# Post-norm attention layer on eight cores: P scaled on VectorE, V stationary in P V, a later transpose of x2, five loads in flight

## The edit

P is multiplied by the reciprocal of its row sums on VectorE, in place in `pr`, before it is transposed (`scale_p`, one operation a head). P V takes V as its stationary operand (64 columns, one head) and the transposed P as the moving one (128 columns), so that its output stands transposed in PSUM; the two heads of a pair write partitions 0 to 63 and 64 to 127. ScalarE copies the two banks to `aoT`. The tile `ao`, its normalisation and its transposes are gone. The transposes of x2 stand behind the scores instead of ahead of P V, those of the first two quarters of P behind the last two projections. `pr` has four buffers and not three. In the beginning five loads are in flight and not three; the biases are loaded from GpSimd's queue, which also casts four more chunks.

```diff
-NP = 3
+NP = 4
...
             def load_chunk(i):
-                if i >= 3:
-                    e.wait_ge(s_raw[home(i - 3)], landed(i - 3))
+                if i >= 5:
+                    e.wait_ge(s_raw[home(i - 5)], landed(i - 5))
...
@@ attend (TensorE)
-                        for hh in range(4):
-                            h = 4 * j + hh
-                            o = sh[b][:, (h % 8) * 64:(h % 8) * 64 + 64]
-                            if not first(w):
-                                e.matmul(o, pT[:, n % NT, 2 * hh, :],
-                                         v_sb[:, (w - 1) % 8, h * 64:h * 64 + 64],
-                                         start=True, stop=False)
-                            t = e.matmul(o, pT[:, n % NT, 2 * hh + 1, :],
-                                         v_sb[:, w % 8, h * 64:h * 64 + 64],
-                                         start=first(w), stop=True)
+                        for hp in range(2):
+                            cols = slice((2 * (j % 2) + hp) * W, (2 * (j % 2) + hp + 1) * W)
+                            for kc in range(1 if first(w) else 0, 2):
+                                for r in range(2):
+                                    h = 4 * j + 2 * hp + r
+                                    t = e.matmul(sh[b][64 * r:64 * r + 64, cols],
+                                                 v_sb[:, (w - 1 + kc) % 8, h * 64:h * 64 + 64],
+                                                 pT[:, n % NT, 2 * (2 * hp + r) + kc, :],
+                                                 start=(kc == 0 or first(w)), stop=(kc == 1))
...
@@ transpose_p (TensorE)
-                        e.wait_ge(s_e, 4 * n + c // 2 + 1)
+                        e.wait_ge(s_sc, 4 * n + c // 2 + 1)
...
-            def transpose_ao(w):
-                bank = free_bank(("AT", w))[:].bitcast(BF16)
-                for half in range(2):
-                    e.wait_ge(s_ao, 2 * w + half + 1)
-                    for c in range(4 * half, 4 * half + 4):
-                        t = e.transpose(bank[:, c * W:(c + 1) * W], ao[:, c * W:(c + 1) * W], ident[:])
...
             def out_proj(w):
-                e.wait_ge(s_da, nth["AT", w])
+                e.wait_ge(s_ao, 2 * w + 2)
...
@@ main loop (TensorE)
                 fold(s, 1)
-                if 2 <= s <= NW + 1:
-                    transpose_x2(s - 2)
                 project(s, 2, 3)
                 if 1 <= s <= NW:
                     attend(s - 1)
...
                     scores(s, 2)
                     scores(s, 3)
-                    transpose_p(s, 0)
-                    transpose_p(s, 1)
-                if 1 <= s <= NW:
-                    transpose_ao(s - 1)
-                project(s, 4, 6)
+                if 2 <= s <= NW + 1:
+                    transpose_x2(s - 2)
...
+                project(s, 4, 6)
+                if s < NW:
+                    transpose_p(s, 0)
+                    transpose_p(s, 1)
                 fold(s, 4)
...
@@ ScalarE
             def evict_ao(w):
-                g = ("AT", w)
-                e.wait_ge(s_dense, number[g] + 1)
                 if w >= 1:
                     e.wait_ge(s_dense, number["WO", w - 1, 1] + 1)
-                e.copy(aoT[:].rearrange("p c f -> p (c f)"), dn[number[g] % 4][:].bitcast(BF16)
-                       ).then_inc(s_da, 1)
+                for b in range(2):
+                    e.wait_ge(s_av, 2 * w + b + 1)
+                    e.copy(aoT[:, 4 * b:4 * b + 4, :].rearrange("p c f -> p (c f)"), sh[b][:]
+                           ).then_inc(s_ao, 1)
...
@@ main loop (ScalarE)
                     exps(s, 0)
+                evict(s, 2, 3)
+                if 1 <= s <= NW:
+                    evict_ao(s - 1)
+                if s < NW:
+                    exps(s, 1)
+                evict(s, 3, 4)
                 if 2 <= s <= NW + 1:
                     evict_x2(s - 2)
                 if s < NW:
-                    exps(s, 1)
-                evict(s, 2, 4)
-                if s < NW:
-                    evict_p(s, 0)
-                if 1 <= s <= NW:
-                    evict_ao(s - 1)
-                if s < NW:
                     exps(s, 2)
                 evict(s, 4, 6)
                 if s < NW:
+                    evict_p(s, 0)
                     exps(s, 3)
...
@@ VectorE
-            def normalise(w):
-                e.wait_ge(s_e, H * (w + 1))
-                e.reciprocal(out=rec[:, w % 2, :], in_=sums[:, w % 2, :]).then_inc(s_rec, 1)
...
-                    e.tensor_tensor(
-                        out=ao[:, b * 512:(b + 1) * 512].rearrange("p (h f) -> p h f", h=8),
-                        in0=sh[b][:].rearrange("p (h f) -> p h f", h=8),
-                        in1=rec[:, w % 2, b * 8:(b + 1) * 8].unsqueeze(2).broadcast_to([128, 8, 64]),
-                        op=ALU.mult).then_inc(s_ao, 1)
+            def scale_p(w, half):
+
+                e.wait_ge(s_e, H * w + 8 * half + 8)
+                hs = slice(8 * half, 8 * half + 8)
+                e.reciprocal(out=rec[:, w % 2, hs], in_=sums[:, w % 2, hs]).then_inc(s_rec, 1)
+                e.wait_ge(s_rec, 2 * w + half + 1)
+                for h in range(8 * half, 8 * half + 8):
+                    p = pr[:, (4 * w + h // 4) % NP, 256 * (h % 4):256 * (h % 4) + 256]
+                    e.tensor_scalar(out=p, in0=p, scalar1=rec[:, w % 2, h:h + 1], scalar2=None,
+                                    op0=ALU.mult).then_inc(s_sc, 1)
...
@@ main loop (VectorE)
                 if s < NW:
                     mask_max(s, 2)
-                    evict_p(s, 1)
+                    scale_p(s, 0)
                     mask_max(s, 3)
...
                 evict(s, 4, 6)
+                if s < NW:
+                    evict_p(s, 1)
                 fold(s, 4)
                 for w in ffn_of(s):
                     add_and_stats(1, w, "WF", s_y2p)
+                if s < NW:
+                    scale_p(s, 1)
                 fold(s, 5)
```

More of the change, by code:

```diff
@@ L83, in build_program @@
     pT = S("pT", [128, NT, NCH, W], BF16)
-    ao = S("ao", [128, D], BF16)
     aoT = S("aoT", [128, NCH, W], BF16)
@@ L141, in build_program @@
     s_rec = sem("s_rec")
+    s_sc = sem("s_sc")
     s_ao = sem("s_ao")
@@ L185, in wait_cast @@
     def wait_cast(e, i):
-        if i >= 32:
-            e.wait_ge(s_cp, i - 31)
+        if i >= 28:
+            e.wait_ge(s_cp, i - 27)
         else:
@@ L254, in build_program @@
         count_fold(s, 1)
-        if 2 <= s <= NW + 1:
-            count(("XT", s - 2), "ACT")
         for g in qkv_groups(s, 2, 3):
@@ L262, in build_program @@
         count_fold(s, 3)
+        if 2 <= s <= NW + 1:
+            count(("XT", s - 2), "ACT")
+        if s == 1:
+            count(("B", 0), "DVE")
+            count(("B", 1), "DVE")
+        for g in qkv_groups(s, 4, 6):
+            count_qkv(g)
         if s < NW:
@@ L265, in build_program @@
             count(("PT", s, 1), "DVE")
-        if 1 <= s <= NW:
-            count(("AT", s - 1), "ACT")
-        for g in qkv_groups(s, 4, 6):
-            count_qkv(g)
         count_fold(s, 4)
@@ L274, in build_program @@
         count_fold(s, 5)
-        if s == 1:
-            count(("B", 0), "DVE")
-            count(("B", 1), "DVE")
         if 1 <= s <= NW:
@@ L299, in _ @@
                 load_chunk(i)
-                if i == 9:
-                    for src, dst in [(bq_h, bqc), (bk_h, bkc), (bv_h, bvc)]:
-                        e.dma_start(out=dst[:], in_=src[:, :]).then_inc(s_bias, 16)
             def load_wf(c):
@@ L480, in transpose_x2 @@
                     t = e.transpose(bank[:, c * W:(c + 1) * W], x2b[:, c * W:(c + 1) * W], ident[:])
-                t.then_inc(s_dense, 1)
-            def transpose_ao(w):
-                bank = free_bank(("AT", w))[:].bitcast(BF16)
-                for half in range(2):
-                    e.wait_ge(s_ao, 2 * w + half + 1)
-                    for c in range(4 * half, 4 * half + 4):
-                        t = e.transpose(bank[:, c * W:(c + 1) * W], ao[:, c * W:(c + 1) * W], ident[:])
                 t.then_inc(s_dense, 1)
@@ L572, in _ @@
                         t.then_inc(s_dense, 1)
+                project(s, 4, 6)
+                if s < NW:
+                    transpose_p(s, 0)
+                    transpose_p(s, 1)
+                fold(s, 4)
+                for w in ffn_of(s):
+                    ffn(w)
+                fold(s, 5)
                 if 1 <= s <= NW:
@@ L646, in exps @@
                 if j == 0 and w >= 2:
-                    e.wait_ge(s_rec, w - 1)
+                    e.wait_ge(s_rec, 2 * (w - 1))
                 for hh in range(4):
@@ L679, in first_norm @@
                              scale=rstd[:, 0, w % 2, :]).then_inc(s_x2b, 1)
-            for i in range(1, 32, 2):
-                if i == 29:
-                    evict_first(2)
+            for i in range(1, 28, 2):
                 e.wait_ge(s_raw[home(i)], landed(i))
@@ L689, in _ @@
```

(28 more changed lines are left out.)

## What the kernel has to compute

```python
q = x @ Wq + bq; k = x @ Wk + bk; v = x @ Wv + bv
# per head and window of 128: keys of this window and of the one before
dots = einsum('bwie,bwje->bwij', bq, bk) * d ** (-0.5)     # masked: causal
attn = softmax(dots)
out = einsum('bwij,bwje->bwie', attn, bv)
a = out @ Wo + bo
x2 = layernorm(x + a)
y = x2 @ W.T + b + (x2 @ V_r) @ C.T
result = layernorm(x2 + y)
```

## The kernel as it stood

| | before |
|---|---|
| median of 3 runs | 1564.06 us (1563.22 to 1565.3) |
| the profiled execution | 1562.88 us, span 1561.3 us |
| TensorE busy | 1465.6 us, 94% |
| VectorE busy | 1059.0 us, 68% |
| ScalarE busy | 1049.5 us, 67% |
| GpSimd busy | 464.2 us, 30% |
| weight loads of TensorE, beside its matmuls | 771.1 us, 49% |

### Profiler output for the unedited kernel

One profiled execution on the slowest core, in us unless ns is written; L12 is line 12 of the kernel. 1 busy time (PEld: TensorE's weight loads), 2 busy tenths in 40 slices (PEclk: granted clock), 3 DMA queues, 4 the chain that ended last, 5 costly groups with the idle time before them and its releaser, 6 DMA issues.

```text
span 1561.3 us, 39015 instructions; the slowest of 8 cores (1554.6 to 1561.3 us)
## 1 busy us (share of the span) xinstructions
PE 1465.6 (94%) x11360; PEld 771.1 (49%) x11360; DVE 1059.0 (68%) x3364; ACT 1049.5 (67%) x2961; POOL 464.2 (30%) x332
## 2 busy tenths in 40 slices
PE   5899999999999999999999999999999999999775
PEld 2344555545555555554554555555455555555442
DVE  3366776776766777677666767767767667766773
ACT  3465667667766766766776676676677667667772
POOL 0041323323322332332332233233233223323332
PEclk9999999999999999999999999999999999999897
DMA  8881212221221221222122122122212212211111
GB/s 244 257 222 58 69 43 60 69 59 45 69 69 35 69 69 45 59 69 59 45 69 68 35 69 68 45 59 69 60 45 68 69 35 69 62 39 46 42 42 54
DMA packets 34428, 110.39 MB, mean 71 GB/s; under 512 B 4208, under 2 KB 4208, under 8 KB 34224
## 3 DMA queue, kind: packets, MB, share of 16 engines
q1 hardware_dynamic: 25920, 92.82, 18.9%
q0 software_dynamic: 8304, 15.08, 5.3%
HBM read 89.40 MB, written 33.55 MB: 79 GB/s over the span
## 4 chain that ended last, share of the span: by engine, by line
PE 79%; ACT 9%; issue 5%; DMA 4%; DVE 1%; ACTq 0%; SPq 0%; DVEq 0%; POOLq 0%
PE dn L498 14%; PE dn L507 14%; PE dn L358 13%; PE dn L372 12%; PE dn L365 9%; ACT x2b L678 5%; PE dn L472 4%; PE sh L438 4%; PE dn L480 3%; PE dn L488 2%; PE sh L460 2%; PE sh L457 2%; DMA wt<-xt 1%; ACT nmr L669 1%; ACT lnv L663 1%
## 5 line engine op out<-in xcount | busy, mean ns | idle before, releaser
L653 ACT ACTIVATE pr<-ms,mneg 128x256 bf16<-128x256 f32 (+1 forms) x1024 | 506.4, 499 | 0.0
L790 DVE CUSTOM_DVE_ANT_0 ms<-sh,mask 128x256 f32<-128x256 f32 (+1 forms) x1024 | 362.0, 415 | 0.0
L945 POOL TENSOR_SCALAR res<-res,rstd,nmr 128x1024 f32<-128x1024 f32 x64 | 76.5, 1195 | 751.9 <-ACT nmr L669 740.4
L818 DVE SCALAR_TENSOR_TENSOR res<-dn,res 128x512 f32<-128x512 f32 x256 | 176.8, 692 | 157.8 <-PE dn L498 138.1
L507 PE MATMUL dn<-wo,aoT 128*128 128x512 bf16 x1024 | 231.5, 379 | 1.4 <-ACT aoT L615 1.4
L358 PE MATMUL dn<-xT,wq 128*128 128x512 bf16 x960 | 230.1, 383 | 1.8 <-ACT xT L685 1.8
L365 PE MATMUL dn<-xT,wk 128*128 128x512 bf16 x960 | 227.0, 379 | 0.0
L498 PE MATMUL dn<-wt,x2T 128*128 128x512 bf16 x976 | 224.7, 384 | 2.2 <-DVE wt L776 2.2
L372 PE MATMUL dn<-wv,xT 128*128 128x512 bf16 x960 | 222.1, 379 | 0.0
L663 ACT ACTIVATE lnv<-mv,eps_c 128x1 f32<-128x1 f32 x128 | 37.6, 294 | 253.4 <-DVE mv L827 249.3
L653 ACT ACTIVATION_READ_ACCUMULATOR pr<-ms,mneg 128x1 f32 x1024 | 197.4, 193 | 0.0
(11 more groups left out here) (99 smaller groups left out, 1726.4 us busy)
## 6 DMA issues: line engine op xcount, KB each, us to landing
res<-x SPq DMA_DIRECT2D x64, 512.0 KB, 5.6
out<-res SPq DMA_DIRECT2D x64, 512.0 KB, 3.4
xT<-xt POOLq DMA_DIRECT2D x56, 256.0 KB, 4.8
wt<-Wo SPq DMA_DIRECT2D x8, 512.0 KB, 5.9
wt<-xt SPq DMA_DIRECT2D x7, 512.0 KB, 5.8
wt<-Wq SPq DMA_DIRECT2D x5, 512.0 KB, 7.0
wo<-Wk SPq DMA_DIRECT2D x4, 512.0 KB, 5.1
wt<-Wk SPq DMA_DIRECT2D x4, 512.0 KB, 5.3
```

Source lines behind the costliest of these rows:

```text
L653: e.activation(pr[:, n % NP, 256 * hh + lo:256 * hh + 256], ms[:, i % NM, lo:2 * W], AF.Exp, bias=mneg[:, w % 2, h:h + 1], scale=-1.0, acc ...
L790: e.tensor_tensor_reduce(out=ms[:, i % NM, lo:2 * W], in0=quad_banks(j)[hh % 2][:, at + lo:at + 2 * W], in1=mask[:, lo:2 * W], scale=-0.12 ...
L818: e.scalar_tensor_tensor(out=y[:, hs], in0=dn[number[g] % 4][:], scalar=1.0, in1=y[:, hs], op0=ALU.mult, op1=ALU.add).then_inc(s_dd, 1)
```

## Forecast, written ahead of the run

TensorE was taken to bound the steady stretch. From 1564 us: minus 33 (attention output transposes), minus 42 (x2b wait), plus 3 (P V), plus 5 (new waits), minus 2 (opening) gave 1495 us, range 1473 to 1530.

## On the chip

Change in run time: +5.1%.

The changed kernel took 1644.01 us (median; 1643.05 to 1645.56), against 1564.68 us of the kernel before in the same comparison: a ratio of 1.0509 (95% interval 1.0491 to 1.0527). It is 79 us slower.

A forecast was written before the change was run, and what follows sets the result against it.

The forecast's parts named there:

- The step that failed: VectorE: by its idle share it can bear 3 us more a window; new waits for its scaled P: plus 5 us.
- TensorE as the bound on both sides: Steady stretch: TensorE busy 1170.09 of 1200 us, so matmul time and matmul waits removed both reach the end.
- The wait for x2b: x2 transposes on TensorE: set behind the scores they should not wait; 42 us of 55.0 us counted back.
- The transposes of the attention output: TensorE: removing these eight transposes a window returns 32 to 39 us over 64 windows, taken as 33.
- the two halves side by side: P V on TensorE: a pair's two heads may run together at the old price, plus 3 us for loads.
- the 30 us net: TensorE: 33 us returned by the removed attention output transposes, against plus 3 us for P V.
- A price of 76 ns a pass: P V on TensorE: without side by side halves, 32 passes take 2.4 us instead of 1.06, plus 86 us.
- The opening: Loads in the first 20 us: closing the gap from 226 to 271 GB/s returns at most 3 us, taken as 2.
- The rival: P V halves not side by side, plus 86 us, and transposes waiting for VectorE's scaling: about 1590 us; slower given 0.05.

## Looking back

### Why the prediction was wrong

The prediction was 1495 us, 69 us faster; the kernel became 79 us slower, 1644 us.

**The main cause: the sixteen multiplications of P on VectorE.** Without them (and the reciprocals), and with everything else of the change in place, the kernel took 1521.85 us; with them it takes 1644.01 us. They cost 122 us. That it is mainly their time in VectorE's queue, and not that someone waits for scaled P, is shown from the other side: sixteen such multiplications a window on a scratch tile that nobody reads, added to the old kernel with only the x2 transposes moved, made it 102.9 us slower (1548.35 to 1651.26 us). In the changed kernel itself TensorE waits for scaled P for 6.7 us in all. The other 19 us of the 122 were not isolated; the end of the span, below, has some of them.

**The step that failed: that VectorE, by its idle share, can bear 3 us more a window, with 5 us in all for new waits.** The size of the addition was about right: between 200 and 1400 us VectorE is busy 940.24 us in 49.8 windows, 18.9 us a window, against 844.13 in 52.3, 16.1 us, which is 2.7 us more. The reading of the idle share was wrong. VectorE takes its work in order, and its idle time lies in fixed places: of 356 us in the kernel before, 326 lie in front of instructions that wait for TensorE, 119 of them for a layer's matmuls, 124 for projections and 64 for P V. The multiplications of the second half stand ahead of the first layer's sums and of the next window's maxima, with hardly any idle time between; what they take moves the next window's first maxima back, from 3.67 us after their scores to 5.60, and with them P V, the exponentials, the copies of the attention output and the fourth quarter of the scores. The cost isn't proportional to the work either: the multiplications cut to 2 columns raise VectorE's busy time from 971.8 to 1126.8 us and cost 43 us; the step from there to full width, to 1232.6 us, costs 79 us. Some slack may have been used up first. The trace shows a second reason: at full width one multiplication in nearly every second half stands still beside a GpSimd operation, 61 times for 0.77 us each or 47 us in all, where the kernel with 2 columns has 6 such stops and 4 us. They lie just ahead of the maxima. No run moved that operation, so what they cost by themselves is not shown.

**The end of the span.** In the last full stages there are no projections, and TensorE has time. There the first matmuls of the dense layer lie as far apart as in the long stretch:

```profile
1542.15 4.82 PE dn L485 x16
...
1566.06 4.81 PE dn L485 x16
...
1587.35 0.21 DVE rec L785
...
1587.66 0.30 DVE pr L789
...
1588.09 1.86 PE dn L467 x16
...
1589.96 4.81 PE dn L485 x16
```

These lines are of the chain that ended last in the changed kernel: 23.9 us a stage. In the kernel before, the same lines lie 18.6 us apart:

```profile
1476.01 3.47 PE dn L498 x16
...
1494.55 3.54 PE dn L498 x16
...
1513.19 3.45 PE dn L498 x16
```

Of the 5.3 us between them, about 2 us is the clock of TensorE, granted at 0.71 from 1560 to 1610 us: the sixteen matmuls take 4.81 us there and not 3.5, and the sixteen transposes of P (L467) that lie on this chain 1.86 us and not the 1.06 of a stage in the long stretch. That leaves some 3 us a stage. Stages with six projection groups (24.1 us) and stages with none (23.9 us) take almost the same time in the changed kernel. The reading is that a loop through VectorE and ScalarE sets its pace, and no longer TensorE's work, where the prediction had TensorE as the bound on both sides; by it, what the change took off TensorE didn't show.

Here, unlike in the long stretch, the chain does run over the scaled P: the reciprocals (L785), a multiplication (L789), the transposes. The last five distances between output projections show what that and the clock may be worth. The multiplications that nobody waits for made them 100.4 us and not 89.3 (11 us more, at a clock of 0.80 between 1548 and 1612 us); in the changed kernel they are 108.4 us, and 92.9 without any scaling (15.5 us more). No run separates the two. Of the 6.7 us of waits for scaled P, 3.4 lie between 1560 and 1610 us.

**The wait for x2b: the wait went, its time mostly did not.** The transposes of x2 waited for x2b, the tile that they read, for 55.0 us in the kernel before, and the prediction counted 42 us of it back. With the x2 transposes moved and nothing else, that wait fell to 5.0 us and the kernel got 16.8 us faster. In a full stage 0.30 us came back (22.96 to 22.66 us) of about 0.56 us; 0.41 us a stage appeared between the transposes of P, most of it at one that now takes a PSUM bank which ScalarE has emptied only 0.25 us before. In the last stages P V waits for maxima instead, 14.0 us.

**The transposes of the attention output and P V.** Removing the transposes was put at 33 us, the two halves side by side at plus 3 us for P V. By the starts of the matmuls these transposes held TensorE for 0.44 us a stage, 28 us over 64. The rest of the change, without any scaling, gave 42 us. By the starts of the output projections the opening has 6.5 us of that and the first 58 distances 38.7 us, of which the x2 move alone gives 17.5; the last five distances lose 4.7 us. The other 21 us of the long stretch were not separated: fewer transposes, the new P V, the new order and the normalisation that this run doesn't do all lie in them. So the 30 us net are not confirmed. The side by side is: the starts of P V's matmuls are 29 ns apart at the median, with 128 columns moving in the changed kernel as with 64 before, and P V takes 1.19 us of TensorE a window by its starts, where it took 0.92; in the kernel without scaling, where it waits less, it takes 1.03. Over 64 windows that is 7 to 17 us more, where 3 was predicted. A price of 76 ns a pass, which the prediction named as the way to a slower kernel, did not occur. The Trainium skill, page "TensorE: Matmul & The Clock Gate", Part 3 on packing small matmuls, says that matmuls in different column groups of the array run at the same time; by that rule the trace agrees, with 29 ns a start.

**The opening.** Five loads in flight moved 302 GB/s between 40 and 60 us and not 271, and the first output projection began 5.4 us earlier on the slowest core, about 2 us earlier at the median of the eight; the prediction had 2 us. It took 271 GB/s for what the loads could reach, which was too low. The biases and four casts moved in the same part, so the number of loads is argued and not isolated.

**The rival.** The prediction's strongest way to a slower kernel was P V's halves one after the other, 86 us more, with the transposes of P waiting for VectorE's scaling about as long as the x2 transposes had waited, for a time of about 1590 us. Its own terms give about 1615 us (1564 - 33 + 86 - 2). It saw VectorE's scaling as a cost, but as a wait of the transposes, which came to 6.7 us, and put most of the loss on P V.

### What to carry to other kernels

Idle time of an in-order engine is no reserve until it is clear where in the queue it lies. Before work is added, follow the queue from the place of the addition to the next instruction that another engine waits for; if no idle time lies between, the addition moves that instruction by nearly its full length (here the maxima moved by 1.93 us for multiplications of 2.44 us). When a new wait heads the list, check that its releaser isn't itself late: here the largest row, 56.7 us, fell to 6.4 us by taking work off a third engine, and reordering its own releaser gained nothing. Here a normalisation of two passes of 0.69 us a window on the way out was exchanged for sixteen small operations on the way in, about 4 us a window, to save 0.44 us of transposes.

### What the runs showed of the hardware

- A multiplication of 128 by 256 bf16 values in SBUF by a column of scalars took 197 ns from start to start on VectorE, and one of 128 by 2 took 131 ns. Two thirds of the price don't depend on the width, so narrower operations save little. The Trainium skill, page "VectorE: DVE Perf Modes", section "The TRN2 errata", says that operations with a source in SBUF pay a fixed extra latency each, and gives 58 cycles plus the columns by the mode's factor at 0.96 GHz, which would be an estimate of 61 ns for 2 columns; it adds that this row is too low for a single operation. The fixed part is there in this trace, and larger than the row's; the measurement decides.
- Beside GpSimd's scaling of a 128 by 1024 float32 tile, one of these multiplications stood still until GpSimd's operation was over:

```profile
905.57 1.38 POOL L933 TENSOR_SCALAR res<-res,rstd,nmr 128x1024 f32<-128x1024 f32 x1 [11.44 <-ACT nmr L656]
905.97 1.07 DVE L789 TENSOR_SCALAR pr<-pr,rec 128x256 bf16<-128x256 bf16 x1
```

  Of the 128 groups of eight, 61 have one such multiplication, 1.07 us long at the mean, and each of the 61 ends 78 to 83 ns after an operation of GpSimd (60 times this scaling, once a cast). The other seven start 196 ns apart, as they do alone, also those that begin while GpSimd's operation is under way. So a group takes 2.44 us and not 1.66, a mean of 309 ns and not 197, but as one stop and not as a slowdown of all eight. GpSimd's operation was longer too: 1390 ns at the mean in these cases and 1195 ns in the kernel before. All but one of the stops lie in the second half of P, just ahead of the maxima. The Trainium skill, page "GPSIMD Engine Reference", section "1. Specifications", says that GpSimd shares its SBUF interfaces with VectorE and that some VectorE instructions contend with it; the trace agrees, with one multiplication of 1.07 us in such a group.
